# Unread TensorE products at the opening and behind the last attention of the first layer

### Which function is being tuned?

```python
x = L0_attn_x                                      # 4 x 512 x 256
mod = (_silu(L0_c) @ L0_wmod).reshape(4, 6, 1, -1)
sa, ca, ga, sb, cb, gb = (mod[:, i] for i in range(6))
...
h = _layernorm(x) * (1 + ca) + sa
x = x + ga * _L0_attn_ref(h, Wq, Wk, Wv, Wo, bo)   # 16 heads, causal, ALiBi
h = _layernorm(x) * (1 + cb) + sb
x = x + gb * _L0_ffn_ref(h, w_gate, w_up, w_down)  # silu(h @ gate) * (h @ up) @ down
mod = (_silu(L1_c) @ L1_wmod).reshape(4, 6, 1, -1)
...
h = _layernorm(x) * (1 + ca) + sa
x = x + ga * _L1_attn_ref(h, ...)                  # 8 heads, windows of 64, gated
h = _layernorm(x) * (1 + cb) + sb
x = x + gb * _L1_ffn_ref(h, ...)                   # a shared expert and 8 routed ones
```

### Which lines change?

Two groups of products whose results nobody reads are put into TensorE's program. The first stands at its very beginning: VectorE sets `utmp` to zero and signals it, and TensorE multiplies 128 x 128 zeros by 128 x 512 zeros five times into bank 6, before it waits for the modulation weights. The second stands behind the gate rows that follow the last attention of the first layer: five products of the identity with `hT_first` (128 x 512) into bank 5. Both are plain float32. The semaphore `warm` is new; to make room `c_gate`, on which nothing waited, gives way to `settled`.

```diff
+EARLY_PRODUCTS = 5
+SEAM_PRODUCTS = 5
...
@@ VectorE
             dve.sem_inc(s["d_kept"], 16)
             dve.sem_inc(s["d_lc"], 1)
+            v.memset(utmp[:, :, :], 0.0).then_inc(s["warm"], 1)
             dve.wait_ge(s["in_x0"], 16)
             ln_stats(0, 0)
             ln_apply(0, 0)
...
                 dve.wait_ge(s["c_g1"], b + 1)
-                v.reciprocal(g1[:, :], small[:, 0:32]).then_inc(s["c_gate"], 1)
+                v.reciprocal(g1[:, :], small[:, 0:32]).then_inc(s["settled"], 1)
...
@@ TensorE, a_core
                 else:
                     pe.wait_ge(s["in_c"], 16 * 9)
                     rows_of_heads(4, wg1, "c_gr", hT_first)
+                    for _ in range(SEAM_PRODUCTS):
+                        mm(ps[:, 5, :], ident[:, :], hT_first[:, 0, :], start=True, stop=True)
...
@@ TensorE, start of the program
+            pe.wait_ge(s["warm"], 1)
+            zeros = utmp[:, :, :].rearrange("p i n -> p (i n)")
+            for _ in range(EARLY_PRODUCTS):
+                mm(ps[:, 6, :], zeros[:, 0:P], zeros, start=True, stop=True)
             pe.wait_ge(s["in_mod0"], 16)
             pe.wait_ge(s["silu_c"], 1)
             mod_columns(0, range(4))
```

More of the change, by code:

```diff
@@ L294, in program @@
         names = """in_x0 in_x in_c in_mod0 in_mod1 in_ident in_const in_wqkv in_wo0 in_ffn in_w1 w_high w_low in_sh
-        rows_kept in_exp in_rt zfill setup_v settled silu_c modT_ps modT_done rows_ps rows_plain
+        rows_kept in_exp in_rt zfill warm setup_v settled silu_c modT_ps modT_done rows_ps rows_plain
         rows_gate guard_v size_ready gates_in in_mod2 pre_pool preset ln_stats ln_mv ln_var ln_rstd xhat_ready a_xT a_h a_qk a_p1
@@ L298, in program @@
         a_pv a_oT a_oTT a_rc a_ctx a_cT a_cTe a_o a_tmp a_x a_xb b_xT b_h b_g b_u b_sg b_gt b_o b_tmp b_x c_xT
-        h_high c_h h_low c_gr c_gx c_gp c_g1 c_gate c_p c_sq c_ss c_rk0 c_rk c_qn c_qT c_qe c_v c_ve c_vm
+        h_high c_h h_low c_gr c_gx c_gp c_g1 c_p c_sq c_ss c_rk0 c_rk c_qn c_qT c_qe c_v c_ve c_vm
         c_s c_mx c_e c_ri c_pT c_pTe c_o c_on c_oT c_oe c_w c_tmp c_x d_h0 d_h d_kept d_yT d_yh d_lr d_lx d_l d_lc d_xT d_hT
```

### What does the profiler show before the change?

The page is one execution under the profiler, slowest core; times in us unless marked ns, Lnnn a source line. Parts: engine busy times, 40 slices in busy tenths (PEclk is TensorE's granted clock), DMA queues, the critical chain, the costliest instruction groups (busy, mean ns, idle before and its releaser), DMA issues.

```text
span 1060.9 us, 16404 instructions
## 1 busy us (share of the span) xinstructions
PE 970.0 (91%) x5816; PEld 669.5 (63%) x5817; DVE 546.8 (52%) x1422; ACT 371.2 (35%) x673; POOL 227.8 (21%) x203
## 2 busy tenths in 40 slices
PE   6778999999999998799889989988999999999996
PEld 4234665556555655587777777877777655566664
DVE  2653666366636663354755565574565454243332
ACT  2245313631353135234643542463464221111110
POOL 4041100110011000003303401420330005345552
PEclk9879999999999999899999999999999999999998
DMA  7990900090009000420000000000030763322220
GB/s 218 205 242 9 120 1 3 7 113 0 2 11 108 1 3 1 159 89 1 2 1 1 20 0 0 0 20 0 0 139 2 262 234 91 109 63 79 77 64 10
DMA packets 49387, 65.42 MB, mean 62 GB/s; under 512 B 11166, under 2 KB 41765, under 8 KB 48823
## 3 DMA queue, kind: packets, MB, share of 16 engines
q1 hardware_dynamic: 45260, 56.38, 22.9%
q0 software_dynamic: 4080, 8.42, 2.6%
HBM read 42.88 MB, written 11.87 MB: 52 GB/s over the span
## 4 chain that ended last, share of the span: by engine, by line
PE 74%; DVE 10%; issue 6%; ACT 5%; POOL 2%; DMA 1%; DVEq 0%; SPq 0%; POOLq 0%; ACTq 0%
PE ps L1366 15%; PE ps L1697 8%; PE ps L1379 8%; PE ps L1874 7%; PE ps L1792 5%; PE ps L1891 4%; PE ps L1468 4%; PE ps L1448 3%; PE ps L1493 3%; PE ps L1680 2%; PE ps L1757 2%; DVE ssq L1100 2%; PE ps L1426 2%; PE ps L1339 1%; DVE arena L1110 1%
## 5 line engine op out<-in xcount | busy, mean ns | idle before, releaser
L949 DVE TENSOR_REDUCE arena<-ps 128x1 f32<-128x512 f32 (+3 forms) x256 | 120.2, 488 | 65.9 <-PE ps L1450 64.4
L1697 PE MATMUL ps<-arena_parts,gates_bc_parts 128*128 128x512 f32 x384 | 108.4, 404 | 4.2 <-DVE arena L1110 3.8
L532 POOL TENSOR_TENSOR rnorm<-ssq,minus_half 128x8 f32<-128x8 f32 x32 | 52.7, 1647 | 251.9 <-DVE ssq L1103 251.9
L646 ACT ACTIVATE arena<-ps 128x1280 f32<-128x1280 f32 x64 | 77.6, 1235 | 75.3 <-PE ps L1495 74.9
L1366 PE MATMUL ps<-arena_parts,gates_bc_parts 128*128 128x512 f32 x256 | 87.0, 430 | 2.2 <-ACT arena_parts L596 1.9
L1448 PE MATMUL ps<-arena 99*128 99x512 bf16 (+3 forms) x256 | 80.6, 326 | 6.6 <-DVE arena L949 5.6
L1697 PEld LDWEIGHTS ps<-arena_parts,gates_bc_parts 128*128 128x128 f32 x384 | 69.3, 188 | 23.4 <-DVE arena L1110 9.3
L1874 PE MATMUL ps<-arena,gates_bc 128*128 x184 | 82.9, 593 | 0.5 <-ACT gates_bc L805 0.5
L1379 PE MATMUL ps<-WA,arena 128*128 128x256 f32 x256 | 73.4, 397 | 0.0
L1493 PE MATMUL ps<-arena 102*128 102x512 bf16 (+3 forms) x256 | 60.9, 307 | 11.4 <-ACT arena L646 5.8
L856 DVE SCALAR_TENSOR_TENSOR utmp<-ps,gates_bc 128x256 f32<-128x256 f32 x64 | 26.8, 419 | 85.7 <-PE ps L1792 53.4
(11 more groups left out here) (216 smaller groups left out, 1917.4 us busy)
## 6 DMA issues: line engine op xcount, KB each, us to landing
arena<-arena SPq DMA_DIRECT2D x96, 128.0 KB, 6.2
arena<-in_gu SPq DMA_DIRECT2D x8, 1024.0 KB, 13.8
WA<-in_dn SPq DMA_DIRECT2D x8, 512.0 KB, 12.3
routed_rows<-arena SPq DMA_DIRECT2D x23, 129.0 KB, 4.0
gates_bc<-routed_rows SPq DMA_DIRECT2D x23, 129.0 KB, 2.1
x_all<-in_x SPq DMA_DIRECT2D x4, 512.0 KB, 7.9
arena<-in_wkv SPq DMA_DIRECT2D x1, 2048.0 KB, 9.6
gates_bc<-mod_rows_kept SPq DMA_DIRECT2D x1, 2048.0 KB
```

The source lines that it names most:

```text
L532: gp.tensor_tensor(rnorm[:, u % 2, :], ssq[:, u % 2, :], minus_half[:, :], ALU.pow)\
L646: ac.activation(probs[:, h % 8, :], banks(3 * (h % 2), 3)[:, 0:KM], ACT.Exp, scale=float(D0) ** -0.5).then_inc(s["a_exp"], 1)
L949: v.reduce_max(rowmax[:, h:h + 1, qt], ps[:, banks_of[u % len(banks_of)], 0:(qt + 1) * P], AX_X)\
L1697: last = mm(ps[:, bank + half, :], h[:, c, t * P:(t + 1) * P], w[:, c, col + half * 512:col + half * 512 + 512], start=(i == 0), stop=(i = ...
```

### What were the times without the change?

| | us |
|---|---|
| median of 3 runs | 1061.81 (1060.86 to 1063.34) |
| the profiled execution | 1062.71 |
| its span in the profile | 1060.9 |
| TensorE matmul busy | 970.0 (91%) |
| VectorE busy | 546.8 (52%) |
| ScalarE busy | 371.2 (35%) |
| GpSimd busy | 227.8 (21%) |

### What happened to the run time?

New time over old: 0.9958, so close to no change.

| | us |
|---|---|
| before, median, run beside it | 1061.81 (1060.67 to 1063.34, 7 runs) |
| after, median | 1057.46 (1053.41 to 1058.93, 7 runs) |
| ratio after to before | 0.9958, 95% interval 0.9941 to 0.9976 |
| profiled execution after, and its span | 1055.86, 1054.1 |

The kernel is faster by 0.42%, with an interval from 0.24 to 0.59%; the forecast was 1057.0 us. The profiled execution is 6.8 us shorter than the one of before, while the medians differ by 4.35. Where the other 2.5 us of that pair come from is taken up further down.

The account below looks back on a forecast made before the run. TensorE's path from the first modulation weights was taken to bound the opening, VectorE's rows at 429.9 us the seam. 1061.8 - 2.8 (opening) - 2.0 (seam) = 1057.0 us, range 1054.2 to 1060.2 us.

Parts of the forecast that it names:

- the opening: Start of the kernel, TensorE's path from the first modulation weights: at most 4.1 us to win, taken as 2.8 us.
- the seam: TensorE's wait from 423.8 to 429.9 us for layer-normed rows: products keep the clock up, worth 2.0 us.
- four slow and six fast: Opening products' ten instructions: 4 x 0.9 + 6 x 0.43 = 6.2 us, from near 1.3 to near 7.5 us.
- projections: Opening, first query/key product, four instructions taking 3.59 us: up to 1.9 us less if the clock is up.
- columns held up: Opening, modulation columns: no delay, as the products end near 7.5 us, before the weights land at 8.2 us.
- columns faster: Opening, modulation columns taking 3.57 us: they lose about 1.7 us if the clock is up.
- transposes and conversions, to the start of the projections: Opening, transposes between modulation columns and first query/key product: 0.5 us less if the clock is up.
- The fear behind the discount: Opening: columns are thin work, the clock may fall again ahead of the projections, so 2.8 of at most 4.1 us.
- 0.5 us for transposes and conversions: Seam, transposes and conversions behind TensorE's wait: about 0.5 us of the seam's 2.0 us.
- 1.5 us behind them: Seam, products behind the transposes and conversions: about 1.5 us of the seam's 2.0 us.
- A gap of 1.65 us: Seam, wait left after the products end at 428.1 us: a gap of 1.8 us should not cost the clock.

### Why was the prediction right, and where its terms were off?

The change puts unread TensorE products into two waits: the wait for the first modulation weights, and the wait for VectorE behind the first layer's last attention. The prediction said that TensorE would reach the work behind both with its clock up, worth 2.8 us at the opening and 2.0 us in the seam, 1057.0 us in all. Measured were 1057.46 us against 1061.81 before.

**The main cause is the clock, not the occupation.** Five broad products at the opening alone gave 1059.05 us (ratio 0.9979, 0.9967 to 0.9990). Thin products, 128 x 4, that held TensorE just as long gave 1064.05 us (1.0022, 1.0010 to 1.0034): the columns behind them took 3.55 us, against 1.84 behind the broad ones. Five products in the seam alone gave 1058.04 us (0.9976, 0.9959 to 0.9994), one gave 1061.82 us (1.0004, 0.9992 to 1.0016). The kernel with one keeps the memset and the new semaphore, so these alone win nothing. The ratios of the two halves multiply to 0.9979 x 0.9976 = 0.9955; both together measured 0.9958. The medians add up less well: 2.6 and 3.6 us for the halves, 4.35 for both. The Trainium skill, page "TensorE: Matmul & The Clock Gate", Part 1, calls the throttled state the default that activity releases; these runs agree for broad products, with 1.84 us for the columns behind them, while 7.42 us of thin ones released nothing (3.55 us).

**The opening: the total was right, its parts were not.** The prediction let the products start at 1.3 us, four slow and six fast, and end near 7.5 us, ahead of the weights, so that nothing was held up. They started at 2.02 us, since the memset they wait for took from 1.48 to 2.0 us, and ran to 9.53 us. The distance from their start to that of the columns, 9.37 - 2.02 = 7.35 us, fits seven slow and three fast ones (7 x 0.85 + 3 x 0.43 = 7.2 us), so the clock came up near 8 us. The columns started 1.15 us late. This delay was missing from the sum. It was made good because the clock, once up, stayed up into the projections, for which the prediction had taken 1.3 us off. That the two errors, 1.15 and 1.3 us, nearly cancel is luck:

| term of the opening | predicted us | in the trace after, us |
|---|---|---|
| columns held up | 0 | +1.15 |
| columns faster | -1.7 | 3.57 to 1.84: -1.73 |
| transposes and conversions, to the start of the projections | -0.5 | 2.91 to 2.33: -0.58 |
| projections | up to -1.9 | 8.72 to 7.11: -1.61 |
| together | -2.8, of at most -4.1 | -2.77 |

The 2.77 us are one trace against one. In the four traces without early products the modulation rows start at 26.45, 26.66, 27.70 and 28.06 us, because the weights land at different times (the columns start between 7.95 and 8.64 us) and because the clock comes up earlier or later within the projections, which take 8.72 to 9.84 us. With five early products they start at 23.29 and 23.89 us. So the opening is worth between 2.6 and 4.8 us from trace to trace, and before's trace was one of the early ones.

The fear behind the discount, that the clock falls again ahead of the projections, was real: with three products, which ended before the weights landed, it was at 0.50 from 12 to 16 us and the projections took 9.64 us. That kernel gave 1060.57 us (0.9986, 0.9976 to 0.9996). Five products with a delay of 1.15 us won 2.6 us in the median, three without one 1.1; the intervals of the two ratios overlap, so that five are better rests on the traces more than on the times.

**The seam: right in this trace, but not in every execution.** The sum allowed 0.5 us for transposes and conversions and 1.5 us behind them. From the output projection to the second layer's first projection it is 51.7 us before and 49.7 after: 2.0 us, of which 0.45 up to the feed-forward's first product and 1.55 behind it. A gap of 1.65 us did not cost the clock. With the five seam products alone, though, one trace has 51.3 us, and with seven one has 51.1 us. In both the clock fell between 433 and 434 us, just behind transposes and the thinly filled start of the feed-forward. So against the trace before the seam gives 2.0 us or 0.4 to 0.6 us, by whether that later fall comes. Where the wait is not filled this stretch varies too: 50.4 to 52.9 us in the five traces without those products. So the traces don't size the seam's term. That it wins is shown by the times: five products there gave the ratio 0.9976, seven 0.9967 (0.9954 to 0.9979), with no interval reaching 1.

**Why the profiled executions differ by 6.8 us and the medians by 4.35.** The same thin passage, transposes followed by a few products with waits between them, stands at the start of each item's feed-forward. The granted clock falls there in some executions. Before, the third such passage reads:

```profile
327.21 1.09 PE L1339 MATMUL ps<-ident,xhat 128*128 128x128 f32 x8 [0.53 <-DVE xhat L851]
328.93 0.97 PE L1366 MATMUL ps<-arena_parts,gates_bc_parts 128*128 128x512 f32 x2 [0.63 <-ACT arena_parts L596]
330.75 0.50 PE L1366 MATMUL ps<-arena_parts,WA_parts 128*128 128x512 f32 x1 [0.84 <-ACT hT L596]
```

and the windows behind its start show the granted clock (after the busy times) down to half:

```profile
330.00:332.00 2.00, 1.25 (x6) 0.83 (x6) 1.79 (x3) 1.98 (x3) 0.00 (x0) 0.96 1.01 164
332.00:334.00 2.00, 2.00 (x7) 1.06 (x5) 0.69 (x2) 0.60 (x1) 0.00 (x0) 0.50 1.18 122
334.00:336.00 2.00, 2.00 (x9) 1.43 (x9) 0.35 (x2) 0.00 (x0) 0.00 (x0) 0.69 1.16 120
```

There were three such falls before (near 120, 226 and 332 us) and two after (near 118 and 225 us). The kernel with three opening products went through the same passage in the same steps and kept its clock at 1.00:

```profile
322.05 1.09 PE L1342 MATMUL ps<-ident,xhat 128*128 128x128 f32 x8 [0.54 <-DVE xhat L853]
323.78 0.97 PE L1369 MATMUL ps<-arena_parts,gates_bc_parts 128*128 128x512 f32 x2 [0.63 <-ACT arena_parts L598]
325.58 0.51 PE L1369 MATMUL ps<-arena_parts,WA_parts 128*128 128x512 f32 x1 [0.83 <-ACT hT L598]
```

Its windows there:

```profile
324.00:326.00 2.00, 1.17 (x4) 0.45 (x4) 1.10 (x2) 1.98 (x4) 0.43 (x1) 1.00 0.61 141
326.00:328.00 2.00, 2.00 (x13) 1.26 (x13) 1.37 (x3) 1.43 (x2) 0.00 (x0) 1.00 1.16 118
```

The eight traces of this study put a price on it. Between the start of the modulation rows and the start of the last output projection no kernel differs from another in what it computes, and yet the time goes by the count of falls. All eight also have the clock down for two stretches between 34 and 68 us, which the table does not count:

| profiled kernel | falls in 90 to 400 us | from modulation rows to output projection, us |
|---|---|---|
| before | 3 | 392.8 |
| seam alone, 5 | 3 | 392.9 |
| after | 2 | 390.9 |
| seam alone, 1 | 2 | 390.8 |
| seam alone, 7 | 2 | 390.9 |
| opening alone, 5 | 1 | 389.3 |
| opening alone, 3 | 0 | 387.7 |
| opening alone, thin | 0 | 387.5 |

A fall costs about (392.8 - 387.6) / 3 = 1.7 us. So the 6.8 us of the profiled pair are 2.77 us of opening, 1.95 us in between, where there is one fall fewer, and 2.0 us of seam. The prediction took the opening and the seam only and had no term for these falls. That they are fewer because of the change isn't shown: before, 33 runs on one chip went from 1057.45 to 1064.70 us, and one profiled execution of each kernel doesn't give a frequency.

The mean granted clock, which is known of every run, goes further. In those 33 runs the ones at 0.985 took 1057.45 and 1057.84 us, the twelve at 0.980 on average 1061.4, the seven at 0.978 on average 1062.7. A fall that costs 1.7 of 1060 us is 0.0016 of that mean. The opening is recorded at 1.00 with and without the five products, so its own gain leaves the mean as it is. With these products alone the median clock of twelve runs is 0.978, against 0.980 before: they did not win by fewer falls. Runs of the same clock (0.977, 0.978 or 0.980) are 3.1 to 3.4 us shorter than before on average with the five broad products, and 1.5 to 1.9 us longer with the thin ones. That is what the traces have at the modulation rows, 3.37 us earlier and 1.69 later.

With the five seam products alone seven of the ten runs have a clock of 0.985 to 0.988 and took 1056.81 to 1058.75 us; the other three, 0.979 to 0.983, took 1060.85 to 1063.03. The trace is of one of these three (0.982). From 0.982 to 0.987 it is 5.3 of 1060 us, an estimate of three falls, and the times differ as much (1062.16 against 1056.81 to 1057.39). So that trace shows the slower kind of run, and the median, 3.6 us under before where the seam was to give 2.0, holds by estimate about one fall fewer than a usual run of the kernel before. Why is not shown.

The Trainium skill, in the same Part 1 of "TensorE: Matmul & The Clock Gate", calls the point at which the clock comes up variable between runs of one kernel. The traces agree: it lay at different places among the same ten instructions, which took 6.91 us in one trace and 7.51 in another.

**What stays open.** Why the clock falls in the same passage in one execution and not in another, and whether the seam products change how often, was not tested. The thin products moved the modulation rows by 1.69 us and the median by 2.4 us; their median clock, 0.978 against 0.980, would allow for the rest, but rests on a rounded figure. The runs of the kernel with both groups (median clock 0.983) have no clocks of the kernel before beside them, so its 4.35 us are not split in this way.

### What carries over to other kernels?

If TensorE waits for a known time and reaches the work behind at its lower clock, try filling the wait with broad products that nobody reads, and size them by what follows: they must last until the clock is up and leave it up when the work begins, even if they hold the work up a little. Here 1.15 us of delay bought 3.9 us in columns, transposes and projections (1.73 + 0.58 + 1.61), while thin products only held TensorE up, and one product in a wait of 6 us did nothing. Don't read such a gain from a pair of profiled executions: count the falls of the clock in both first, compare the same stretch, and look at the mean clock of the other runs to see whether the profiled one is a usual one.

### What did the runs show of the hardware?

- The record of the granted clock stood at 1.00 from the start of the span in every trace, while the opening's instructions of 128 x 512 started 0.85 us apart, against 0.43 once the clock was up. Ahead of the first fall the durations tell the clock and the record doesn't; after it, both agree (0.50 at 12 to 16 us with three opening products, where such instructions were slow again). The two levels are half and full speed. In the Trainium skill, "TensorE: Matmul & The Clock Gate", Part 1, they are 1.2 and 2.4 GHz.
- Products of zeros by zeros brought the clock up: the columns behind five of them took 1.84 us instead of 3.57.
- The clock fell without any long wait. Behind transposes and a few thinly spread products, with single waits of 0.53 to 0.84 us, it was at 0.50 in one trace and stayed at 1.00 through the same steps in another. Each such fall cost about 1.7 us.
- Thirty-four instructions of 128 x 4 kept TensorE nominally busy for 7.42 us, the columns and transposes behind them for 5.4 us more, and the clock did not come up.
